# Moving the rotary addition to GpSimd and the queries' low part to VectorE in a fused decoder layer

**Profiler page.** The page is one execution under the profiler, slowest core; times in us unless marked ns, Lnnn a source line. Parts: engine busy times, 40 slices in busy tenths (PEclk is TensorE's granted clock), DMA queues, the critical chain, the costliest instruction groups (busy, mean ns, idle before and its releaser), DMA issues.

```text
span 315.1 us, 5622 instructions; the slowest of 8 cores (309.1 to 315.1 us)
## 1 busy us (share of the span) xinstructions
PE 265.8 (84%) x1810; PEld 243.0 (77%) x1810; DVE 248.5 (79%) x648; ACT 213.3 (68%) x552; POOL 190.2 (60%) x160
## 2 busy tenths in 40 slices
PE   5678777999999923999999999999999860696996
PEld 2467676789998912999999999999998660396995
DVE  0669969999999931869999898998986458588883
ACT  1377596999997950568988869898775239032761
POOL 0047677774997507679878574686753017591880
PEclk9598899999999985899999999999999996757999
DMA  6783401000100000052000000000695000040000
GB/s 146 247 249 117 134 1 69 0 1 3 68 2 0 2 0 1 0 189 113 2 1 2 0 3 2 1 0 2 195 319 239 2 0 0 0 152 0 0 2 19
DMA packets 4781, 17.99 MB, mean 57 GB/s; under 512 B 912, under 2 KB 1808, under 8 KB 3600
## 3 DMA queue, kind: packets, MB, share of 16 engines
q1 hardware_dynamic: 4752, 17.63, 16.9%
HBM read 17.50 MB, written 0.13 MB: 56 GB/s over the span
## 4 chain that ended last, share of the span: by engine, by line
PE 63%; DVE 19%; issue 8%; ACT 5%; POOL 3%; DMA 2%; DVEq 0%; POOLq 0%
PE proj_ps L444 15%; PE acc_ps L444 13%; PE o_ps L444 10%; PE score_ps L444 5%; PE pt_ps L510 5%; PE score_ps L497 3%; PE acc L444 3%; PE gate_ps L444 2%; DMA x_res<-x_in 2%; DVE q_rot L965 2%; PE up_ps L444 2%; DVE xn L1060 2%; DVE q_rot L948 1%; PE pt_ps L576 1%; DVE proj_lo L922 1%
## 5 line engine op out<-in xcount | busy, mean ns | idle before, releaser
L760 ACT ACTIVATE probs<-probs,row_max 128x128 f32<-128x128 f32 (+1 forms) x128 | 57.1, 450 | 7.0 <-DVE row_max L984 6.2
L1377 POOL TENSOR_TENSOR probs<-probs,row_inv 128x512 f32<-128x512 f32 (+1 forms) x32 | 47.9, 1499 | 11.2 <-DVE row_inv L1007 11.2
L1350 POOL TENSOR_TENSOR swap<-swap,sin_sb 128x512 f32<-128x512 f32 x32 | 46.3, 1448 | 12.3 <-ACT swap L733 12.2
L444 PE MATMUL proj_ps<-xnt_hi,proj_hi 128*128 128x256 f32 x160 | 49.7, 311 | 4.3 <-DVE q_rot L948 2.3
L444 PE MATMUL proj_ps<-xnt_hi,proj_lo 128*128 128x256 f32 x160 | 47.0, 294 | 0.0
L444 PE MATMUL proj_ps<-xnt_lo,proj_hi 128*128 128x256 f32 x160 | 47.0, 294 | 0.0
L965 DVE TENSOR_TENSOR q_rot<-q_rot,swap 128x512 f32<-128x512 f32 x32 | 36.6, 1143 | 11.6 <-POOL swap L1350 11.6
L510 PE MATMUL pt_ps<-ident,probs 128*128 128x128 f32 x192 | 29.7, 279 | 15.1 <-POOL probs L1377 13.1
L510 PEld LDWEIGHTS pt_ps<-ident,probs 128*128 128x128 f32 x192 | 23.7, 144 | 19.7 <-POOL probs L1377 13.7
L780 ACT ACTIVATE o_hi<-o_ps 128x512 fp32r<-128x512 f32 x32 | 18.8, 588 | 29.0 <-PE o_ps L444 28.8
L444 PEld LDWEIGHTS proj_ps<-xnt_hi,proj_hi 128*128 128x128 f32 x160 | 32.7, 204 | 6.3 <-DVE q_rot L948 2.7
(11 more groups left out here) (183 smaller groups left out, 836.2 us busy)
## 6 DMA issues: line engine op xcount, KB each, us to landing
raw_late<-expert_in SPq DMA_DIRECT2D x5, 1152.0 KB, 15.3
raw_early<-expert_in SPq DMA_DIRECT2D x3, 1152.0 KB, 6.6
stage<-wq_in SPq DMA_DIRECT2D x4, 512.0 KB, 4.8
stage<-wo_in SPq DMA_DIRECT2D x4, 512.0 KB, 3.6
x_res<-x_in SPq DMA_DIRECT2D x4, 256.0 KB, 6.0
ctx_raw<-ctx_in SPq DMA_DIRECT2D x1, 1024.0 KB, 8.9
stage<-wk_in SPq DMA_DIRECT2D x1, 512.0 KB, 7.9
stage<-wv_in SPq DMA_DIRECT2D x1, 512.0 KB, 6.3
```

Source lines behind the costliest of these rows:

```text
L444: last = nc.tensor.matmul(dst, a, b_, start=start and n == 0, stop=stop and n == 2, skip_group_check=skip)
L760: last = nc.scalar.activation(p, p, ACT.Exp, bias=row_max[:, s % 2, h, blk:blk + 1], scale=-1.0, accum_out=row_sum[:, s % 2, h, blk:blk + 1])
L1350: nc.gpsimd.tensor_tensor(v, v, sin_sb[:].unsqueeze(1).to_broadcast([P, 2, T]), ALU.mult).then_inc(rope_sin, 1)
L1377: nc.gpsimd.tensor_tensor(p, p, inv, ALU.mult).then_inc(prob_norm, 1)
```

**Timings so far.**

| what | value |
|---|---|
| time, median of 3 runs | 315.53 us (314.2 to 315.77) |
| span of the profiled execution, slowest core | 315.1 us |
| the eight cores in that execution | 309.1 to 315.1 us |
| TensorE busy (matmul) | 265.8 us, 84% |
| VectorE busy | 248.5 us, 79% |
| ScalarE busy | 213.3 us, 68% |
| GpSimd busy | 190.2 us, 60% |

**Computes.**

```python
def rotate_half(x):
    x1, x2 = jnp.split(x, 2, axis=-1)
    return jnp.concatenate([-x2, x1], axis=-1)

def apply_rope(u, sin, cos):
    return u * cos[None, :, None, :] + rotate_half(u) * sin[None, :, None, :]
...
q = jnp.dot(x, q_kernel).reshape(b, t, H, D)   # H = 16, D = 128
k = jnp.dot(x, k_kernel).reshape(b, t, HK, D)  # HK = 4
q = apply_rope(q, sin, cos)
k = apply_rope(k, sin, cos)
...
scores = jnp.einsum('bnqhd,bnkhd->bnhqk', qb, kw).astype(jnp.float32) * scale
scores = jnp.where(mask[None, :, None], scores, jnp.float32(-1e+30))
probs = jax.nn.softmax(scores, axis=-1).astype(v.dtype)
```

**Change tried.** The addition `dst + swap` of all keys and queries moves from VectorE to GpSimd, directly behind the multiplication by the sine of the same unit. The subtraction that makes the low part of the queries moves from GpSimd to VectorE. In VectorE's turn the low part of the first query half stands where its addition stood, and that of the second half stands at the turn's end.

```diff
@@ VectorE
-                def rotate(unit):
-                    ...
-                    nc.vector.tensor_tensor(dst, dst, add, ALU.add).then_inc(rope_done, 1)
+                def query_low(s, t):
+                    if not 0 <= s < STEPS:
+                        return
+                    dve.wait_ge(rope_hi, 3 * s + t + 2)
+                    hs = slice(2 * t, 2 * t + 2)
+                    lower(q_lo[:, s % 2, hs, :], q_rot[:, 1, s % 2, hs, :], q_hi[:, s % 2, hs, :]).then_inc(q_low, 1)
@@ VectorE, the loop of turns
                     pt_half(turn - 2, 2)
                     if turn >= 1:
-                        rotate_query(turn + 1, 0)
+                        query_low(turn + 1, 0)
                     if turn >= 3:
                         value(turn + 1, 0)
                     residual(turn - 7)
...
                         maxima(turn, 3)
-                    if turn >= 1:
-                        rotate_query(turn + 1, 1)
                     if turn >= 3:
                         first_stats(turn + 5)
                     query(turn + 2, 0)
-                    rotate_key(turn + 2)
                     inverse_sums(turn)
...
                     pt_half(turn - 1, 1)
+                    if turn >= 1:
+                        query_low(turn + 1, 1)
@@ GpSimd
+                def rotate(unit):
+                    kind, which, t = unit
+                    j = 0 if kind == "K" else 1 + t
+                    pool.wait_ge(proj_free, unit_no[unit] + 1)
+                    pool.wait_ge(rope_sin, 3 * which + j + 1)
+                    ...
+                    nc.gpsimd.tensor_tensor(dst, dst, add, ALU.add).then_inc(rope_done, 1)
+
+                def rotate_query(s, t):
                     if 0 <= s < STEPS:
                         times_sin(("Q", s, t))
-
-                def query_low(s, t):
-                    ...
-                    nc.gpsimd.tensor_tensor(q_lo[:, s % 2, hs, :], q_rot[:, 1, s % 2, hs, :],
-                                            q_hi[:, s % 2, hs, :].bitcast(F32), ALU.subtract).then_inc(q_low, 1)
+                        rotate(("Q", s, t))
@@ GpSimd, the loop of turns
                     normalise(turn, 0)
...
-                    if turn >= 1:
-                        query_low(turn + 1, 1)
...
                     normalise(turn, 1)
-                    query_times_sin(turn + 2, 1)
-                    key_times_sin(turn + 3)
+                    rotate_query(turn + 2, 1)
+                    rotate_key(turn + 3)
...
-                    query_low(turn + 2, 0)
...
-                    query_times_sin(turn + 3, 0)
+                    rotate_query(turn + 3, 0)
```

More of the change, by code:

```diff
@@ L1130, in _ @@
                 nc.vector.memset(minus_one[:], -1.0).then_inc(consts_set, 1)
[L1131 to L1137, removed]
                 def key(s):
@@ L1164, in _ @@
                 query(0, 0)
-                rotate_key(0)
                 lower_piece("wq1")
@@ L1168, in _ @@
                 key(1)
-                rotate_query(0, 0)
                 lower_piece("wv")
-                rotate_query(0, 1)
                 key_low(0)
-                rotate_key(1)
+                query_low(0, 0)
                 query(1, 0)
+                query_low(0, 1)
                 maxima(0, 0)
-                rotate_query(1, 0)
                 query(1, 1)
@@ L1179, in _ @@
                 maxima(0, 1)
-                rotate_query(1, 1)
+                query_low(1, 0)
                 value(0, 0)
@@ L1184, in _ @@
                 maxima(0, 3)
+                query_low(1, 1)
                 first_stats(4)
@@ L1351, in times_sin, with rotate_key @@
                                                 ALU.mult).then_inc(rope_sin, 1)
-                def key_times_sin(s):
+                def rotate(unit):
[3 more added lines that the diff above has]
+                    pool.wait_ge(rope_sin, 3 * which + j + 1)
+                    if kind == "K":
+                        dst, add = k_rot[:, which % 2, :], swap[:, 0, 0:T]
+                    else:
+                        dst = q_rot[:, :, which % 2, 2 * t:2 * t + 2, :].rearrange("p b a n -> p a b n")
+                        add = swap[:, j, :].rearrange("p (a b n) -> p a b n", a=2, b=TPB)
+                    nc.gpsimd.tensor_tensor(dst, dst, add, ALU.add).then_inc(rope_done, 1)
+                def rotate_key(s):
                     if 0 <= s < STEPS:
                         times_sin(("K", s, 0))
-                def query_times_sin(s, t):
+                        rotate(("K", s, 0))
+                def rotate_query(s, t):
                     if 0 <= s < STEPS:
                         times_sin(("Q", s, t))
-                def query_low(s, t):
[L1363 to L1366, removed]
-                    nc.gpsimd.tensor_tensor(q_lo[:, s % 2, hs, :], q_rot[:, 1, s % 2, hs, :],
-                                            q_hi[:, s % 2, hs, :].bitcast(F32), ALU.subtract).then_inc(q_low, 1)
+                        rotate(("Q", s, t))
                 def normalise(s, blk):
@@ L1437, in _ @@
                 first_rstd(0)
[L1438 to L1445, removed]
+                rotate_key(0)
+                rotate_query(0, 0)
+                rotate_query(0, 1)
+                rotate_key(1)
+                rotate_query(1, 0)
+                rotate_query(1, 1)
                 lower_piece("wo0")
-                query_low(1, 0)
-                query_low(1, 1)
-                key_times_sin(2)
+                rotate_key(2)
                 first_rstd(4)
-                query_times_sin(2, 0)
+                rotate_query(2, 0)
                 for turn in range(20):
```

**Effect.** The edit cost 10.3% of the run time.

The changed kernel took 348.0 us in the median (346.7 to 350.3, four runs) against 315.2 us for the kernel before in the same comparison: a ratio of 1.103, 95% interval 1.097 to 1.109. It is 10% slower, far outside the range. The profiled execution took 350.3 us; its slowest core spans 348.5 us.

A forecast was written before the change was run, and what follows sets the result against it. TensorE was taken to bound plain turns, VectorE only the startup. A startup gain of 1 to 2 us, less 0.5 to 1 us at turn 5, gave about 1 us faster: 314.6 us, range 309.5 to 319.5 us.

The forecast's parts named there:

- part of what it won: In VectorE's turn, stopping for the first half's high part where it added before spends part of about 2.0 us per step.
- in the steady turns TensorE sets the end: In plain turns TensorE is busy all 12.00 us, so nothing of VectorE's 2.0 us reaches the end.
- GpSimd's extra load: Per step GpSimd takes 3.62 us of additions, loses 1.65 us of low parts: about 2.0 us more.
- a lag would be mostly hidden: GpSimd's lag of 2 to 4 us would be mostly hidden by TensorE's projections and output products.
- the reduction of turn 5: A later arrival at the largest value of turn 5 would cost about 0.5 to 1 us.
- VectorE's gain: Per step VectorE gives up 2.86 us of additions, takes two low parts of about 0.41 us: wins about 2.0 us.
- The key's addition: The key addition leaving VectorE each step, estimated by its half size at about 0.57 us.
- The startup's gain: In the six units ahead of the loop, VectorE is freed and GpSimd's chain replaces it: 1 to 2 us gained.
- The prediction's own case for a slower kernel: GpSimd's overload unhidden in turns 3 to 5 and after the stall, row maxima delayed: about 319 us; chance slower 0.33.

**Why the prediction was wrong.**

**The main cause: a wait that was seen and priced far too low.** The prediction was 314.6 us, the measured time 348.0 us. The prediction named the cause: VectorE would stop for the first half's high part where it had added before, and this would spend part of the 2.0 us that it won per step. In the changed kernel VectorE stood 45.5 us in front of the queries' low parts, 2.8 us a step (30.4 us at the first halves and 12.2 us at the second halves, which the prediction did not mention, the rest ahead of the loop), and the steps came 2.3 us later each. When the first half's low part alone was made later on VectorE, where its high part is ready, the kernel took 324.9 us instead of 348.0 us. When ScalarE made the high parts earlier and VectorE's order stayed as changed, the stops shrank to 2.8 us and the kernel took 319.9 us. The step that failed is the term "part of what it won". The stops were longer than what VectorE won, and here a stop was not paid out of saved busy time: the instructions behind it in VectorE's order, which were ready, came late too. At 209.9 us VectorE stopped for 3.66 us with `v_lo` due; TensorE then idled 1.80 us for it, and ScalarE 2.31 us for TensorE. The order around the wait could have been read ahead of time: in the code, ScalarE's high part stood behind its copies of the outputs and of the transposed probabilities and behind an exponential, while VectorE's low part stood ahead of the instructions that answer to those copies.

**That in the steady turns TensorE sets the end, so that nothing of VectorE reaches it, did not survive the new wait.** A full TensorE in one window shows that the others come in time in this order of work; it is no margin that a new wait may use up. From 206 to 218 us TensorE now has 10.07 of 12 us, where it had 12.00. VectorE was nearly full in those turns too (11.12 of 12 us from 158 to 170 us), and the startup was not the only place where it was at its limit, as the prediction read the windows. In the kernel before, from 62 to 74 us (the second number is TensorE's busy time, the fourth VectorE's):

```profile
62.00:74.00 12.00, 11.90 (x80) 10.32 (x79) 12.00 (x33) 11.84 (x33) 8.15 (x7) 1.00 0.01 2
```

**GpSimd's extra load was the right mechanism with too small a price.** The prediction gave GpSimd 2.0 us a step more; its busy time rose by 23.5 us over 16 steps, 1.5 us a step. The addition was priced about rightly (1.448 us expected, 1.37 us measured). That a lag would be mostly hidden was too hopeful: with the additions alone moved, and no new stop on VectorE, the kernel took 323.8 us, 2.2% more (1.3% to 3.1%). GpSimd was then busy 11.57, 11.71 and 11.57 of 12 us in three windows on end, and the reduction of turn 5, the largest value of the second input, came 3.0 us later, where 0.5 to 1 us was forecast. The price depends on the order of the other engines: with the changed kernel's GpSimd and ScalarE's high parts earlier, that reduction came 0.8 us later (113.69 against 112.91 us) and the whole excess was 1.2% (0.4% to 2.0%). The share of GpSimd's load in the 33 us is left open.

**VectorE's gain was smaller than forecast.** 2.0 us a step were expected, 32 us in all; its busy time fell by 11.3 us. The low parts were priced at 0.41 us by a row of the key's low part and took 1.03 us in the mean, 33.0 us in all; nine that ran with GpSimd idle took 0.42 or 0.43 us, the others overlapped with GpSimd's work. The key's addition, estimated at 0.57 us, had taken 0.87 us in the mean, so VectorE lost more work than was counted, and still won less. This is not the main cause: with the low parts later they still took 25.6 us in all, and the kernel 324.7 us.

**The startup's gain came, a little below the forecast, and did not last.** The first step's probabilities were normalised at 42.01 instead of 42.93 us, 0.9 us earlier where 1 to 2 us were expected. It was gone a step later (55.73 against 54.70 us).

**The prediction's own case for a slower kernel had both parts** (GpSimd's overload not hidden, and VectorE's new wait ahead of the row maxima) and the wrong size: about 319 us against 348.0 us. With the low parts alone moved the ratio to the kernel before is 1.095, with the additions alone 1.022, with both 1.103: less than the two effects added up, though the intervals allow the plain sum.

**What to carry to other kernels.**

Before moving an instruction to another engine, write down for its new place which engine's instruction it waits for, and what that engine has to finish first in its own order; if that engine's work in turn waits for what stands behind the new place, the move closes a ring from turn to turn, and the price can reach every engine in it, however little the instruction itself takes. Put the consumer behind an instruction that already waits for something later in the producer's order (here this alone gave back 23 us), or move the producer forward. And a helper engine that is busy 73% of the span, as GpSimd was with the additions alone moved, can be nearly full for 36 us on end where the work bunches: price the bunch, not the average.

**What the runs showed that was not expected.**

The same subtraction of 128x256 on VectorE took between 0.41 and 2.27 us in the changed kernel. A long one, in VectorE's timeline and beside it in GpSimd's:

```profile
205.48 2.12 DVE L922 TENSOR_TENSOR q_lo<-q_rot,q_hi 128x256 fp32r<-128x256 f32 x1 [1.00 <-ACT q_hi L750]
```

```profile
204.41 2.90 POOL L1367 TENSOR_TENSOR probs<-probs,row_inv 128x512 f32<-128x512 f32 x2
```

It ran from 205.48 to 207.60 us, while GpSimd normalised until 207.31 us: it ended 0.29 us after GpSimd did. At 213.57 us, with GpSimd idle, the same subtraction took 0.43 us. Of the 32 subtractions nine had GpSimd idle for all of their time, and these took 0.42 or 0.43 us; the other 23 overlapped with GpSimd's work and took 0.41 to 2.27 us. The Trainium skill, "SBUF — State Buffer", section "Who interferes with whom", says that a VectorE instruction with two SBUF inputs contends with a GpSimd instruction that reads SBUF. The durations above agree with it.

The addition of 128x512 with both operands in SBUF, 1.143 us in the mean on VectorE in the kernel before, took 0.69 us there at 165.99 us. On GpSimd one of the same shape took 1.30 us (at 208.90 us of the changed kernel).

The Trainium skill, "GPSIMD Engine Reference", section "4.1 Engine selection", calls two-input operations on GpSimd about twice as slow as on VectorE. These two durations agree (1.30 against 0.69 us).
